# Attention kernel on eight cores: the rescaling of the probabilities on GpSimd instead of VectorE

## What was changed

The multiplication of the five units of a batch by their factors moves, as it is, from VectorE's program to GpSimd's. VectorE still computes the factors, now into one of two buffers `gu`, and signals `gud`; GpSimd waits for it, does the five `tensor_scalar` and signals `scd`, on which the transpose waits as before. GpSimd's weight loads, which were one loop, are put at fixed slots between the batches.

```diff
@@ -306,7 +306,7 @@
     fr = view(m, 5, F32); m += 20
     den = view(m, 2, F32); m += 8
     rec = view(m, 2, F32); m += 8
-    gu = view(m, 5, F32); m += 20
+    gu = [view(m + i * 20, 5, F32) for i in range(2)]; m += 40
     amx = view(m, 8, F32); m += 32
     asum = view(m, 8, F32); m += 32
     adf = view(m, 80, F32); m += 320
@@ -336,7 +336,7 @@
...
+             "sd", "mnd", "xd", "rmd", "fd", "gud", "scd", "pvd", "yev", "fld", "fqe", "qr", "fse",
...
@@ -1113,19 +1113,13 @@
             e.reciprocal(out=rec, in_=den).then_inc(sem["dv"], 1)
             nv += 1
             e.wait_ge(sem["dv"], nv)
-            if b:
-                e.wait_ge(sem["scd"], b)
-            e.tensor_scalar(out=gu[:, 0:k], in0=fu[par][:, 0:k], scalar1=rec[:, 0:1], scalar2=None,
+            if b > 1:
+                e.wait_ge(sem["scd"], b - 1)
+            e.tensor_scalar(out=gu[par][:, 0:k], in0=fu[par][:, 0:k], scalar1=rec[:, 0:1], scalar2=None,
                             op0=ALU.mult)
-            e.tensor_scalar(out=gu[:, k:5], in0=fu[par][:, k:5], scalar1=rec[:, 1:2], scalar2=None,
-                            op0=ALU.mult).then_inc(sem["dv"], 1)
-            nv += 1
-            e.wait_ge(sem["dv"], nv)
-            for x in range(5):
-                un = UNITS[(5 * b + x) % NS]
-                pv = pb[par][:, un["col"]:un["col"] + 512 * un["n"]]
-                t = e.tensor_scalar(out=pv, in0=pv, scalar1=gu[:, x:x + 1], scalar2=None, op0=ALU.mult)
-            t.then_inc(sem["scd"], 1)
+            e.tensor_scalar(out=gu[par][:, k:5], in0=fu[par][:, k:5], scalar1=rec[:, 1:2], scalar2=None,
+                            op0=ALU.mult).then_inc(sem["gud"], 1)
+            e.wait_ge(sem["gud"], b + 1)
 
         for b in range(3):
             e.wait_ge(sem[f"ks{b}"], 16 * KS_TOTAL[b])
@@ -1302,9 +1296,8 @@
     @block.gpsimd
     def _(e):
         e.dma_start(out=adap, in_=adap_in).then_inc(sem["adp"], 16)
-        for i in range(NPIECE):
-            if not by_pool(i):
-                continue
+
+        def load_piece(i):
             slot, before = piece_slot(i), BEFORE[i]
             if before is not None:
                 fs, fv = piece_free(before)
@@ -1318,6 +1311,31 @@
             else:
                 src = w_p[i - KV_PIECES - 64]
             e.dma_start(out=ring[slot], in_=src).then_inc(sem[f"wg{slot}"], 16)
+
+        def scale_batch(b):
+
+            par = b % 2
+            e.wait_ge(sem["gud"], b + 1)
+            for x in range(5):
+                un = UNITS[(5 * b + x) % NS]
+                pv = pb[par][:, un["col"]:un["col"] + 512 * un["n"]]
+                t = e.tensor_scalar(out=pv, in0=pv, scalar1=gu[par][:, x:x + 1], scalar2=None, op0=ALU.mult)
+            t.then_inc(sem["scd"], 1)
+
+        for i in range(SWP):
+            load_piece(i)
+        for i in range(KV_PIECES, KV_PIECES + 5):
+            load_piece(i)
+        for n in range(NSLOT + 1):
+            h, i = n // NS, n % NS
+            if n and n % 5 == 0:
+                scale_batch(n // 5 - 1)
+            if i == 1 and h + 1 < H:
+                load_piece(KV_PIECES + 2 * (h + 2) + 1)
+            if i == 11 and h + 1 < H:
+                load_piece(KV_PIECES + 2 * (h + 3))
+        for i in range(KV_PIECES + 67, NPIECE):
+            load_piece(i)
 
     stack.close()
     return nc
```

More of the change, by code:

```diff
@@ L338, in build_program @@
              "adp", "xo0", "xo1", "mkl", "cs",
-             "sd", "mnd", "xd", "rmd", "fd", "scd", "pvd", "yev", "fld", "fqe", "qr", "fse",
+             "sd", "mnd", "xd", "rmd", "fd", "gud", "scd", "pvd", "yev", "fld", "fqe", "qr", "fse",
              "fue", "fgu", "gd", "pfd", "fae", "ax", "pa", "ptd", "fpe", "pjd", "pev", "pod"]
```

## The computation

```python
def reference(L0_attn_x, L0_attn_w_attn, L0_attn_w_proj, L0_attn_adapter_wte, L0_attn_gating, L0_ffn_weight, L0_ffn_bias, L0_ffn_centroids, L0_ffn_assignments):
    def _L0_attn_ref(x, w_attn, w_proj, adapter_wte, gating):
        ...
        q, k, v = jnp.split(qkv, 3, axis=-1)          # 32 heads of 128
        q = _apply_rope(q, cos, sin)
        k = _apply_rope(k, cos, sin)
        scores = jnp.einsum('bhqd,bhkd->bhqk', q, k) / jnp.sqrt(jnp.asarray(hd, x.dtype))
        scores = jnp.where(causal, scores, jnp.asarray(-jnp.inf, x.dtype))
        attn = jax.nn.softmax(scores, axis=-1)
        y = jnp.einsum('bhqk,bhkd->bhqd', attn, v)
        ...
        ascores = gating[0] * jax.nn.softmax(ascores.astype(jnp.float32), axis=-1).astype(q.dtype)
        y = y + jnp.einsum('bhqk,xhkd->bhqd', ascores, av)
        y = y.transpose(0, 2, 1, 3).reshape(B, T, C)
        return jnp.einsum('btc,oc->bto', y, w_proj)

    def _L0_ffn_ref(input, weight, bias, centroids, assignments):
        ...
        dense = x @ weight.T + bias
        out = jnp.where(query_sel[:, None] & row_sel[None, :], dense, jnp.zeros((), dense.dtype))

    x = L0_attn_x                                     # 2 x 4096 x 4096, float32
    xn = _layernorm(x, axis=-1)
    s = _L0_attn_ref(xn, ...)
    g = _silu(_L0_ffn_ref(xn, ...))
    x = x + s * g
    return x
```

## The kernel as it stood

| what | value |
|---|---|
| time, median of 3 runs | 7298.91 us (6988.35 to 7645.55) |
| profiled execution: its time | 6992.92 us |
| profiled execution: its span | 6991.3 us, cores 6971.8 to 6991.3 us |
| whole span, busy | PE 6218.7 us (89%), DVE 3602.8 (52%), ACT 1298.2 (19%), POOL 85.3 (1%) |
| 5500 to 5700 us, busy of 200 us | PE 157.94, DVE 128.42, ACT 74.51, POOL 2.64 |
| 5500 to 5700 us, granted TensorE clock, DMA share | 0.89, 0.69 |
| first transposes of three consecutive heads issued at | 5480.53, 5549.50, 5620.12 us |

### One profiled run, no edit

One profiled execution on the slowest core, in us unless ns is written; L12 is line 12 of the kernel. 1 busy time (PEld: TensorE's weight loads), 2 busy tenths in 40 slices (PEclk: granted clock), 3 DMA queues, 4 the chain that ended last, 5 costly groups with the idle time before them and its releaser, 6 DMA issues.

```text
span 6991.3 us, 88979 instructions; the slowest of 8 cores (6971.8 to 6991.3 us)
## 1 busy us (share of the span) xinstructions
PE 6218.7 (89%) x31752; PEld 2825.4 (40%) x31752; DVE 3602.8 (52%) x6426; ACT 1298.2 (19%) x2530; POOL 85.3 (1%) x165
## 2 busy tenths in 40 slices
PE   1499999999999999999999899777778777877799
PEld 0144444444444444444444344343434333334344
DVE  4754454464545545454543213666666666666321
ACT  0111101111111111111110001333333333333100
POOL 0000000000000000000000000000000000000000
PEclk9999999999999999999999999988888888888899
DMA  6699999856545755545533625766666666666765
GB/s 188 161 227 235 208 221 219 235 192 186 164 144 175 220 176 167 174 158 173 197 111 117 123 99 108 141 136 137 133 139 135 136 136 137 135 137 135 178 170 148
DMA packets 1038692, 1138.14 MB, mean 163 GB/s; under 512 B 813920, under 2 KB 895792, under 8 KB 960688
## 3 DMA queue, kind: packets, MB, share of 16 engines
q1 hardware_dynamic: 1015072, 964.59, 50.4%
q0 software_dynamic: 23184, 167.86, 14.2%
HBM read 954.52 MB, written 194.66 MB: 164 GB/s over the span
## 4 chain that ended last, share of the span: by engine, by line
PE 75%; DVE 13%; issue 5%; DMA 3%; ACT 2%; SPq 1%; DVEq 1%; ACTq 0%
PE ps L647 26%; PE ps L639 25%; PE ps L710 7%; PE ps L787 6%; DVE arena L1127 3%; PE ps L747 3%; DVE arena L1093 3%; PE ps L611 2%; PE ps L778 2%; ACT arena L1249 2%; PE ps L609 2%; DMA arena<-x_tm 1%; PE ps L672 1%; DMA st_d<-arena 1%; SPq L492 1%
## 5 line engine op out<-in xcount | busy, mean ns | idle before, releaser
L647 PE MATMUL ps<-arena 128*128 128x512 bf16 x8192 | 1815.4, 380 | 34.9 <-DVE arena L872 34.9
L639 PE MATMUL ps<-arena 128*128 128x512 bf16 x8192 | 1825.5, 380 | 0.0
L647 PEld LDWEIGHTS ps<-arena 128*128 128x128 bf16 x8192 | 782.8, 98 | 1002.5 <-issue 91.9
L639 PEld LDWEIGHTS ps<-arena 128*128 128x128 bf16 x8192 | 782.4, 98 | 959.1 <-issue 59.8
L710 PE MATMUL ps<-arena 128*128 128x512 bf16 x4096 | 1099.7, 412 | 0.7 <-DVE arena L872 0.7
L1093 DVE TENSOR_REDUCE arena<-ps 128x1 f32<-128x1024 f32 (+1 forms) x640 | 702.8, 1115 | 654.0 <-PE ps L753 405.3
L1249 ACT ACTIVATE arena<-ps,arena 128x1024 bf16<-128x1024 f32 (+1 forms) x640 | 657.2, 1027 | 1397.6 <-DVE arena L1093 1375.8
L870 DVE TENSOR_TENSOR arena<-ps,arena 128x512 f32<-128x512 f32 x320 | 220.8, 690 | 1134.4 <-PE ps L639 887.7
L747 PE MATMUL ps<-arena 128*128 128x512 bf16 x1152 | 387.3, 410 | 458.7 <-ACT arena L1249 458.4
L922 DVE TENSOR_TENSOR arena<-arena 128x512 bf16<-128x512 f32 x512 | 352.0, 688 | 765.9 <-ACT arena L1209 765.9
L1209 ACT ACTIVATE arena<-arena 128x512 bf16<-128x512 f32 x512 | 320.7, 626 | 1978.3 <-DVE arena L909 1912.7
(11 more groups left out here) (88 smaller groups left out, 2674.1 us busy)
## 6 DMA issues: line engine op xcount, KB each, us to landing
arena<-wbf SPq DMA_DIRECT2D x192, 1024.0 KB, 7.1
arena<-x_tm SPq DMA_DIRECT2D x128, 1024.0 KB, 7.9
arena<-x_fm SPq DMA_DIRECT2D x256, 512.0 KB, 4.6
arena<-w_kv POOLq DMA_DIRECT2D x64, 1024.0 KB, 18.1
wbf<-arena SPq DMA_DIRECT2D x64, 1024.0 KB, 21.0
kT_d<-arena SPq DMA_DIRECT2D x256, 128.0 KB, 5.6
v_d<-arena SPq DMA_DIRECT2D x256, 128.0 KB, 2.7
arena<-xh_d SPq DMA_DIRECT2D x32, 1024.0 KB, 15.4
```

The source lines that it names most:

```text
L639: t = e.matmul(out=acc, lhsT=ring[piece_slot(p)][:, cc * 128:(cc + 1) * 128], rhs=xs[g][:, cc * 512:(cc + 1) * 512], start=(cc == 0), stop ...
L647: t = e.matmul(out=acc, lhsT=xs[g][:, c0:c0 + 128], rhs=ring[piece_slot(p)][:, (cc % 8) * 512:(cc % 8 + 1) * 512], start=(cc == 0), stop=( ...
```

## Timing with the edit

New time over old: 1.079, so slower.

The changed kernel is slower: 1.079 times the time before, 95% interval 1.075 to 1.084. The profiled execution has a span of 7540.2 us against 6991.3 us, 549 us more.

A forecast was written before the change was run, and what follows sets the result against it. TensorE was taken to stall 3.6 us per batch on exponentials held up by VectorE's burst. From 6990 us, minus 205 (burst), minus 35 (clock), plus 40 (late batches) gave 6790 us, between 6630 and 7150 us.

The forecast's parts named there:

- The gain: Attention stage: rescaling leaves VectorE's burst, 2.1 us a batch, at most 265 us, less some 60 us, so 205 us taken.
- the clock: TensorE's 512-column matmuls, 412 ns here against 380 ns in the projection: shorter stalls may return 20 to 100 us, 35 taken.
- At the rate of VectorE's reduce GpSimd needs 5.5 us, which just fits into 6 us: GpSimd's rescaling of 4608 elements per row, assumed at 1.22 us for 1024: 5.5 us within about 6 us left.
- If GpSimd needs 11 us the time is 7200 us: Rival: factors to landing 19 us against a 17.4 us batch, TensorE waits 1.6 us net each; slower by over 2%: 0.25.
- The transpose needs 7.9 us, which leaves GpSimd about 6 us: Between factors and value matmuls: of 14 us, the transpose takes 7.9 us, leaving GpSimd about 6 us for its rescaling.
- the way from the factors to the landed transpose may be as long as one batch: Attention pipeline, in the rival's sum: 19 us from factors to landing exceeds a batch's 17.4 us, so TensorE waits 1.6 us net.
- VectorE held up by GpSimd: Slower VectorE work beside a busy GpSimd: with bursts of shorter stall, some 60 us taken off the 265 us gain.

## Looking back

### Why the prediction was wrong

**What made the kernel slower.** The rescaling is on the way from the factors to the value matmuls, and the change made that way more than two and a half times as long: about 10 us (2.1 us on VectorE and 7.9 us in the transpose) became 26 us. Two things did it. GpSimd needs 12.9 us for a batch, 2.86 us for a unit of 1024 columns where VectorE needed 0.48. And GpSimd, which works through its program in order, now holds each 1 MB weight load until a rescaling is done (one rescaling ended and its load went out at 5530.5 us), so that the load goes out together with the transpose that waits for the same rescaling; those transposes, every second one, land after 13 us in place of 7 to 9. Value matmuls of the changed kernel waited 992 us for transposes, before 31 us.

**The size of each.** With the rescaling left out of both engines, and the loads issued when their slots come free, the kernel took 6702 us: taking the work off VectorE is worth 300 us. With all five units on GpSimd and each load in the middle of a rescaling, so that the transposes landed after a median of 7.3 us, it took 7206 us: GpSimd costs about 500 us. With the loads where the change puts them it takes 7542 us: the collision costs 336 us more. So 7001 - 300 + 505 + 336 = 7542 us. The terms hold in this order only: with the rescaling left out of both engines, the collision cost only about 62 us (6765 against 6702 us).

**The gain, at most 265 us from VectorE's shorter burst, of which I took 205, and 20 to 100 us from the clock, of which I took 35: right in kind, a little small.** I took 240 us in all; without rescaling, and with the loads going out as before, the kernel was 300 us faster. The wait for the exponentials fell from 458 to 252 us, and the mean filler matmul from 412 to 394 ns. In the changed kernel itself the wait fell to 120 us; the gain was there and was paid back at the transposes.

**"At the rate of VectorE's reduce GpSimd needs 5.5 us, which just fits into 6 us": the step that failed.** It took the rate of VectorE's reduce (1.22 us for 1024) for an engine of which the profile had no row. The measured time is 12.9 us, 2.4 times as much. At the measured 60 us for each microsecond, the 7.4 us more are some 440 of the 752 us between 6790 and 7542 us. The Trainium skill, in "GPSIMD Engine Reference", section 4.1, calls GpSimd "roughly line-rate" for operations with one input; the traces do not agree, with 2856 ns for 1024 bf16 columns and 1558 ns for 512 in the changed kernel, and 322 ns for 16 in the kernel without rescaling, that is (2856 - 1558) / 512 = 2.5 ns a column against VectorE's 1.2 ns in the reduce.

**"If GpSimd needs 11 us the time is 7200 us": right in its cause, and its number is luck.** The rival, behind a chance of 0.25 for a slower kernel, said that TensorE would wait for the transpose in every batch for what the way is longer than a batch. TensorE does wait there. The kernel with 12.9 us on GpSimd and no collision took 7206 us, but by the rival's own sum 12.9 us would have made the way 12.9 + 7.9 = 20.8 us, 3.4 us more than a batch of 17.4 us, and the time about 7425 us. A price per microsecond that is twice the measured one, and 11 us where 12.9 were needed, nearly cancel. The rival left out the second cause as well, and the range ended at 7150 us.

**"The transpose needs 7.9 us, which leaves GpSimd about 6 us": the second step that failed, taken from the kernel before as if it were fixed.** It holds only as long as no weight load starts with it. With the loads where the change puts them nothing was left: the kernel that left three of the five units out, with 4.8 us on GpSimd, took 7059 us, more than the kernel before. At 60 us for each microsecond, 5.5 us on GpSimd would have given some 7100 us, an estimate; so the speed that I assumed would not have saved the forecast of 6790 us. The diff showed that the loads go behind the rescaling, and I read that as a matter of weights arriving in time, of which they had plenty, and not as a matter of what their transfer meets. With the rescaling put back on VectorE and the loads still tied to it, the kernel took 7983 to 8005 us, 14% over the kernel before and more than the changed kernel: there a load starts 0.46 us behind every second transpose, and the transpose lands after a median of 33 us on the slowest core.

**That the way from the factors to the landed transpose may be as long as one batch: a wrong rule.** The value matmuls of a batch stand ten slots, two batches, behind its scores, and so do the exponentials that write the buffer which the transpose reads. The factors of batch b+2 come one batch after the values of batch b. Two batches together therefore take the way L plus the one batch S that TensorE works through between a landed transpose and the next factors. In the changed kernel values of a batch began at 5543.5 us, GpSimd started on the batch two later at 5561.5 us, S = 18 us, and the way L = 26 us makes 44 us for two batches, 22 a batch, where before it was 17.4. S hardly changes: its median over the batches whose values wait for the transpose is 16.3 to 16.9 us in the changed kernel, without rescaling, with two of five units, and with the loads in the middle. So a microsecond on the way costs half a microsecond a batch, 64 us over 128 batches. With 0.3, 4.8 and 12.9 us on GpSimd the kernel took 6765, 7059 and 7542 us, 60 to 65 us for each microsecond. The same rule gives what would have been free without the collision, as an estimate: at the 15.0 us a batch of the kernel without rescaling and with the loads going out as before, L may be 30.0 - 16.4 = 13.6 us, which is 7.3 us for the transpose and about 6 us for GpSimd. No run tested this.

**A rival that the trace excludes: VectorE held up by GpSimd.** The Trainium skill, in "SBUF — State Buffer", section "SBUF: two separate sides", says that the two engines share an exclusive lock: of a VectorE instruction with two SBUF inputs and a GpSimd instruction that reads SBUF, the one that starts first keeps it for its whole length, and the other blocks. The instructions of lines 1032, 1037 and 875 have two SBUF inputs and stand right behind the factors while GpSimd rescales. Durations in the changed kernel (min/median/max ns):

```profile
...
L1032 DVE SCALAR_TENSOR_TENSOR arena<-arena x52: 691/693/694, 4541.6 to 6740.9; 128x512 f32<-128x512 f32 x52
...
```

```profile
...
L875 DVE TENSOR_TENSOR arena<-arena x53: 691/693/802, 4515.7 to 6785.7; 128x512 bf16<-128x512 f32 x53
...
```

Between 4500 and 6600 us GpSimd was at work beside all instructions of line 875 and beside half of those of line 1032; in the kernel before, where GpSimd does not compute, their medians are 692 and 693 ns too. At most 0.11 us is lost in one, where a GpSimd unit is 2.86 us long. The trace does not bear the blocking out for VectorE. For GpSimd it does, where VectorE is first: this unit started 0.02 us behind an instruction of line 1037 and took 3.39 us, where the 193 units beside which VectorE did nothing took 2.83 to 2.85 us.

```profile
5082.58 0.69 DVE L1037 TENSOR_TENSOR arena<-arena 128x512 bf16<-128x512 f32 x1 [0.17 <-DVE arena L1032]
```

```profile
5082.60 3.39 POOL L1322 TENSOR_SCALAR arena<-arena 128x1024 bf16<-128x1024 bf16 x1
```

Of 512 units of 1024 columns some 30 are longer in this way, most of them by 0.27 us, which is 9 us in the whole kernel. So the 12.9 us a batch are GpSimd's own speed, to 0.1 us.

**What stays open.** Why a weight load and a transpose that start together slow each other, and why the order within half a microsecond decides between 13 and 33 us, was not found. In a case of 32 us the 16 DMA engines were busy for most of the time and moved 60 GB/s, where the mean of the kernel before between 5000 and 6000 us is 137 GB/s; no run took one of the two transfers apart.

### What to carry to other kernels

Before work is moved to an idle engine, find or measure what that engine needs for one such tile; that it is idle says nothing of its speed, and the rate assumed here was off by a factor of 2.4 (12.9 us a batch where 5.5 were assumed). Then ask what else is in that engine's queue: putting work in front of DMA issues moves the transfers, and they may land on top of one that is on the critical path. The slack of a pipelined loop is counted by its lookahead: here, with two batches in flight, a longer way costs half of itself in each batch as soon as it is the limit.

### What the runs showed of the hardware

- A GpSimd `tensor_scalar` on bf16 in SBUF took 322 ns for 16 columns, 1558 ns for 512 and 2856 ns for 1024; VectorE took 348 ns for 512 and 482 ns for 1024 of the same operation.
- A DMA transpose of a batch of 4608 columns lands after a median of 7.3 us with no weight load near it or with a 1 MB load by GpSimd's queue issued 8 us ahead, after 8.7 us if the load went out 4 to 5 us ahead, after 10.5 us at 1.5 to 4 us, after 13 us if the two start within 0.3 us, and after 28 to 33 us if the load follows by 0.3 to 0.6 us; in that last case the load takes 30 us too, in place of 8 to 9.
- A GpSimd unit that started while VectorE still had 0.40 us to go in a `tensor_tensor` with both inputs in SBUF took 3.11 us in place of 2.83, and 3.39 us with 0.68 us to go; VectorE's own instruction, started while GpSimd was at work, kept its 0.69 us.
- After a wait of 14.7 us the filler runs slow for a while. Six matmuls took 2.76 us right behind the value matmul that had waited until 5543.5 us, against 1.46 us from 5554.2 us on. TensorE was granted 0.50 of its full clock, the lower of its two levels, from 5543 to 5549 us, and 0.97 in the 7 us behind (engines' busy us, then clock, DMA share, GB/s):

```profile
...
5543.00:5549.00 6.00, 5.49 (x26) 3.11 (x27) 0.75 (x1) 1.20 (x2) 1.44 (x1) 0.50 1.04 286
5549.00:5556.00 7.00, 7.00 (x48) 3.54 (x46) 3.06 (x4) 3.68 (x7) 0.00 (x0) 0.97 0.46 103
...
```

Over the stretch from 5500 to 5700 us it was 0.83 where it had been 0.89 before:

```profile
...
5500.00:5700.00 200.00, 130.29 (x829) 67.22 (x830) 90.89 (x168) 63.63 (x127) 114.47 (x49) 0.83 0.53 107
...
```
